# Output projection's second half by node tile, and the first gate units' products split between node tiles 0 and 1 and tile 2

### What is the reference?

```python
x = x + gnn(layernorm(x), edges, ...)      # q, k, v projected twice, masked attention of 16 heads,
                                           # out @ wo.T + bo at the end
x = x + ffn(layernorm(x), ...)

def ffn(x, ...):                           # _tlin(x, w, s) = (x @ w.T) * s; w1, w2: 512 x 1024
    h = silu(_tlin(x, w1_w, w1_s)) * _tlin(x, w2_w, w2_s)
    h = gelu(_tlin(h, h1_w, h1_s))         # h1, h2: 512 x 512
    h = gelu(_tlin(h, h2_w, h2_s))
    return _tlin(h, w3_w, w3_s)            # w3: 1024 x 512
```

### Which lines change?

The second half of the projection goes through all four units for node tile 0, then for tile 1, then for tile 2 (before: units 52 and 53 for all three tiles, then units 54 and 55 tile by tile). Each node tile is transposed by itself: tile 0 behind the projection of tile 1, tile 1 ahead of the last unit of tile 2, tile 2 behind the first gate products. Tiles 0 and 1 are turned into four banks of two features each (256 columns a feature), tile 2 into two banks of four; ScalarE and VectorE write `xt_hi` and `xt_lo` in four pieces and two pieces of 128 x 512 instead of eight of 128 x 384. The first two gate units are multiplied in 32 products of 256 columns (tiles 0 and 1) and 32 of 128 columns (tile 2). Tiles 1 and 2 are each normalised half on ScalarE and half on VectorE. VectorE takes one more low part (`DVE_LOWS` 3 to 4, one less on GpSimd), and its order is new; so is the place of ScalarE's splits of units 60 to 63.

```diff
@@ -55,11 +55,15 @@
 PROB_BANKS = ((5, 6, 2), (4, 5, 6))
 V2_BANKS = ((4, 5, 6), (7, 2, 3))
 TURN_BANKS = (0, 1, 2, 6, 7, 3, 4, 5)
+PAIR_BANKS = (0, 1, 2, 7)
+LAST_BANKS = (3, 5)
+GATE_BANKS = ((4, 6), (2, 3), (0, 1), (2, 3))
+EARLY = 2 * P
 
 
 U_IV, U_Q, U_AT, U_WO, U_F1, U_H1, U_W3, UNITS = 8, 16, 32, 48, 56, 64, 68, 72
 FFN_UNITS = UNITS - U_F1
-DVE_LOWS = 3
+DVE_LOWS = 4
 
 C_BV, C_BQ, C_BK, C_BIQ, C_BIK, C_BIV = 0, 8, 16, 24, 40, 56
 C_S1, C_S2, C_H1, C_H2, C_ALL = 72, 76, 80, 84, 88
@@ -109,7 +113,7 @@
         ve = place("ve", [P, NT], F32, 4)
         sd = place("sd", [P, NT], F32, 4)
         rstd = place("rstd", [P, NT], F32, 4)
-        shift = place("shift", [P, 2], F32, 4)
+        shift = place("shift", [P, NT], F32, 4)
         tmp3 = place("tmp3", [P, NT], F32, 4)
         negmax = place("negmax", [P, 2, NT], F32, 4)
         psums = place("psums", [P, 2, NT], F32, 4)
@@ -288,7 +292,7 @@
 
         def flag_cell(q):
 
-            b = 6 if q == 0 else 4 if q < FFN_UNITS // 2 - 1 else 0
+            b = 6 if q == 0 else 5 if q == 1 else 4 if q < FFN_UNITS // 2 - 1 else 0
             return bank[b][0:1, q:q + 1]
 
         def ffn_ring(u):
@@ -298,6 +302,14 @@
         def ffn_act(n):
 
             return (f_in_hi[:, n], f_in_lo[:, n]) if n < 8 else (w3_in_hi[:, n - 8], w3_in_lo[:, n - 8])
+
+        def turned_pair(p):
+
+            return bank[PAIR_BANKS[p]][:].rearrange("p (f c) -> p f c", f=2)
+
+        def turned_last(h):
+
+            return bank[LAST_BANKS[h]][:].rearrange("p (f c) -> p f c", f=4)
 
         block = ctx.enter_context(nc.Block())
 
@@ -492,35 +504,55 @@
                 act.wait_ge(unit_used, v - (RING - 1) + 1)
                 split_hi(v, slot, count)
 
-            def layernorm(n):
-
-                def deviation(s):
-                    act.wait_ge(ln_step[s], LN_STEPS[s] * n + 1)
-                    nc.scalar.activation(sd[:, s:s + 1], ve[:, s:s + 1], ACT.Sqrt).then_inc(ln_sd[s], 1)
-
-                deviation(0)
-                for s in range(2):
-                    if n == 0 and s == 1:
-                        act.wait_ge(code_nat, 1)
-                        act.dma_start(codes_nat, ncode[:]).then_inc(codes_out, 16)
-                        split_hi(0, 0, 1)
-                        deviation(2)
-                    act.wait_ge(ln_step[s], LN_STEPS[s] * n + LN_STEPS[s])
-                    for hf in (slice(0, HALF), slice(HALF, FEAT)):
-                        nc.scalar.activation(xn[:, s, hf], xs[:, s, hf], ACT.Identity, scale=rstd[:, s:s + 1],
-                                             bias=shift[:, s:s + 1]).then_inc(normed, 1)
-                    if n == 1 or s == 0:
-                        deviation(s + 1)
-                    else:
-                        split_hi(1, 1, 1)
-
-            def turned_hi(n):
+            def deviation(n, s):
+                act.wait_ge(ln_step[s], LN_STEPS[s] * n + 1)
+                nc.scalar.activation(sd[:, s:s + 1], ve[:, s:s + 1], ACT.Sqrt).then_inc(ln_sd[s], 1)
+
+            def normalise_half(s, half):
+                hf = slice(half * HALF, (half + 1) * HALF)
+                nc.scalar.activation(xn[:, s, hf], xs[:, s, hf], ACT.Identity, scale=rstd[:, s:s + 1],
+                                     bias=shift[:, s:s + 1]).then_inc(normed, 1)
+
+            def first_layernorm():
+                deviation(0, 0)
+                act.wait_ge(ln_step[0], LN_STEPS[0])
+                normalise_half(0, 0)
+                normalise_half(0, 1)
+                deviation(0, 1)
+                act.wait_ge(code_nat, 1)
+                act.dma_start(codes_nat, ncode[:]).then_inc(codes_out, 16)
+                split_hi(0, 0, 1)
+                deviation(0, 2)
+                act.wait_ge(ln_step[1], LN_STEPS[1])
+                normalise_half(1, 0)
+                normalise_half(1, 1)
+                split_hi(1, 1, 1)
+
+            def second_layernorm():
+                deviation(1, 0)
+                act.wait_ge(ln_step[0], 2 * LN_STEPS[0])
+                normalise_half(0, 0)
+                normalise_half(0, 1)
+                deviation(1, 1)
+                act.wait_ge(ln_step[1], 2 * LN_STEPS[1])
+                normalise_half(1, 0)
+                for p in range(4):
+                    act.wait_ge(turned, KT + p + 1)
+                    nc.scalar.activation(xt_hi[:, 2 * p:2 * p + 2, 0:EARLY], turned_pair(p), ACT.Copy).then_inc(act_hi, 1)
+                deviation(1, 2)
+                act.wait_ge(ln_step[2], 2 * LN_STEPS[2] + 1)
+                normalise_half(2, 1)
+                for h in range(2):
+                    act.wait_ge(turned, KT + 4 + h + 1)
+                    nc.scalar.activation(xt_hi[:, 4 * h:4 * h + 4, EARLY:NODES], turned_last(h), ACT.Copy).then_inc(act_hi, 1)
+
+            def turned_hi():
                 for f in range(KT):
-                    act.wait_ge(turned, KT * n + f + 1)
+                    act.wait_ge(turned, f + 1)
                     nc.scalar.activation(xt_hi[:, f], bank[TURN_BANKS[f]][:, 0:NODES], ACT.Copy).then_inc(act_hi, 1)
 
-            layernorm(0)
-            turned_hi(0)
+            first_layernorm()
+            turned_hi()
             act.wait_ge(spx_ready, 2)
             nc.scalar.activation(spx[:, 2], spx[:, 1], ACT.Exp).then_inc(sp_act, 1)
             act.wait_ge(sp_act, 1)
@@ -647,12 +679,9 @@
             split_ahead(13, 0)
             ffn_split_hi(U_F1 + 2)
             ffn_split_hi(U_F1 + 3)
+            second_layernorm()
             ffn_split_hi(U_F1 + 4)
             ffn_split_hi(U_F1 + 5)
-            layernorm(1)
-            turned_hi(1)
-            ffn_split_hi(U_F1 + 6)
-            ffn_split_hi(U_F1 + 7)
 
             def hidden_hi(n):
                 act.wait_ge(f_mul, n + 1) if n < 4 else act.wait_ge(f_act, n + 1)
@@ -663,8 +692,11 @@
                 act.wait_ge(unit_used, U_F1 + 2 * j + 1 + 1)
                 if j >= 2:
                     act.wait_ge(f_mul, j - 1)
-                nc.scalar.activation(ffn_g[:, j % 2], bank[2 * (j % 2)][:, 0:NODES], ACT.Silu,
+                nc.scalar.activation(ffn_g[:, j % 2], bank[GATE_BANKS[j][0]][:, 0:NODES], ACT.Silu,
                                      scale=col[:, C_S1 + j:C_S1 + j + 1]).then_inc(f_act, 1)
+                if j == 0:
+                    ffn_split_hi(U_F1 + 6)
+                    ffn_split_hi(U_F1 + 7)
                 ffn_split_hi(U_F1 + 2 * RING + 2 * j)
                 hidden_hi(j)
                 ffn_split_hi(U_F1 + 2 * RING + 2 * j + 1)
@@ -735,12 +767,11 @@
                     nc.vector.tensor_scalar(xn[:, s, hf], xs[:, s, hf], mv[:, s, 0:1], rstd[:, s:s + 1],
                                             ALU.subtract, ALU.mult).then_inc(normed_2, 1)
 
-            def turned_lo(n):
+            def turned_lo():
                 for f in range(KT):
-                    dve.wait_ge(act_hi, 4 * KT * n + f + 1)
+                    dve.wait_ge(act_hi, f + 1)
                     nc.vector.tensor_tensor(xt_lo[:, f], bank[TURN_BANKS[f]][:, 0:NODES], f32(xt_hi[:, f]),
                                             ALU.subtract).then_inc(act_lo, 1)
-
 
             dve.wait_ge(x_sem[0], 16)
             batch_stats(0, (0, 1))
@@ -778,7 +809,7 @@
             nc.vector.tensor_scalar(spx[:, 1], spx[:, 0], -1.0, None, ALU.mult).then_inc(spx_ready, 1)
             dve.wait_ge(spx_ready, 1)
             nc.vector.tensor_tensor(spx[:, 1], spx[:, 1], spx[:, 0], ALU.min).then_inc(spx_ready, 1)
-            turned_lo(0)
+            turned_lo()
             first_split_lo(1)
 
             def compare(u):
@@ -1001,29 +1032,55 @@
             split_ahead(12, 2)
             ffn_split_lo(U_F1)
             check(U_F1)
+            split_ahead(12, 3)
+            ffn_split_lo(U_F1 + 1)
+            check(U_F1 + 1)
             dve.wait_ge(xbo, NT)
             for s in range(NT):
                 residual(0, s)
+            split_ahead(13, 0)
             dve.wait_ge(resid, NT)
             for s in range(NT):
                 batch_stats(s, (0,), False)
-            split_ahead(12, 3)
-            ffn_split_lo(U_F1 + 1)
-            split_ahead(13, 0)
-            check(U_F1 + 1)
             ffn_split_lo(U_F1 + 2)
-            check(U_F1 + 2)
-            for s in range(NT):
+
+            def moments_of(s):
                 residual(1, s)
                 dve.wait_ge(resid, NT + s + 1)
                 batch_stats(s, (1,))
                 moments(1, s)
                 variance(1, s)
-                inverse(1, s, range(LN_STEPS[s] - 1))
-                if s == 0:
-                    flag(0)
-            normalise_nodes(1, 2)
-            turned_lo(1)
+
+            def normalise_half(s, half):
+                hf = slice(half * HALF, (half + 1) * HALF)
+                nc.vector.tensor_scalar(xn[:, s, hf], xs[:, s, hf], mv[:, s, 0:1], rstd[:, s:s + 1],
+                                        ALU.subtract, ALU.mult).then_inc(normed_2, 1)
+
```

(110 more changed lines are left out.)

### Where does the old version spend its time?

The page is one execution under the profiler, slowest core; times in us unless marked ns, Lnnn a source line. Parts: engine busy times, 40 slices in busy tenths (PEclk is TensorE's granted clock), DMA queues, the critical chain, the costliest instruction groups (busy, mean ns, idle before and its releaser), DMA issues.

```text
span 399.1 us, 6111 instructions
## 1 busy us (share of the span) xinstructions
PE 357.0 (89%) x1934; PEld 327.9 (82%) x1934; DVE 293.2 (73%) x772; ACT 207.9 (52%) x366; POOL 202.4 (51%) x170
## 2 busy tenths in 40 slices
PE   6779999999999999901899999999988999899896
PEld 5779998889999999901898988988967787799674
DVE  4967879877677775519676977878877797776836
ACT  3845343343333434401487887887877645754640
POOL 3803777777777778773043344334332100899300
PEclk9698999999999999965699999999999999899999
DMA  7976688684585944560014413423337344151004
GB/s 247 415 238 208 114 239 224 197 251 142 169 202 163 216 128 138 170 184 30 1 54 100 138 55 92 134 65 94 99 99 250 131 150 155 59 162 47 0 2 158
DMA packets 21725, 57.06 MB, mean 143 GB/s; under 512 B 6033, under 2 KB 6225, under 8 KB 21697
## 3 DMA queue, kind: packets, MB, share of 16 engines
q1 hardware_dynamic: 16576, 52.81, 43.6%
q0 software_dynamic: 4016, 3.59, 3.0%
q10 hardware_dynamic: 1104, 0.30, 0.3%
HBM read 50.10 MB, written 3.44 MB: 134 GB/s over the span
## 4 chain that ended last, share of the span: by engine, by line
PE 27%; DMA 19%; DVE 18%; POOL 15%; issue 13%; ACT 6%; DVEq 1%; ACTq 0%; POOLq 0%
POOL table L440 15%; DMA table<-evalue,cell 12%; PE bank L1310 8%; PE bank L1109 6%; DVE prob L887 4%; PE bank L1199 3%; PE bank L1095 3%; PE bank L1345 3%; DMA rows<-codes 2%; DMA table<-diag 2%; PE bank L1176 2%; PE bank L1189 2%; DVE present L948 2%; ACT prob L583 2%; ACT q L577 1%
## 5 line engine op out<-in xcount | busy, mean ns | idle before, releaser
L440 POOL DMA_INDIRECT table<-evalue,cell x96 | 105.8, 1102 | 46.1 <-issue 25.3
L488 ACT ACTIVATE w_hi<-stage 128x1024 fp32r<-128x1024 f32 x56 | 59.0, 1055 | 27.4 <-PE bank L1109 17.8
L458 POOL TENSOR_TENSOR w_lo<-stage,w_hi 128x1024 fp32r<-128x1024 f32 x14 | 33.5, 2396 | 73.6 <-ACT w_hi L488 73.6
L1095 PE MATMUL bank<-xt_hi,w_hi 128*128 128x384 f32 x184 | 62.2, 338 | 2.6 <-DVE w_lo L774 2.6
L1095 PE MATMUL bank<-xt_lo,w_hi 128*128 128x384 f32 x184 | 62.2, 338 | 0.0
L1095 PE MATMUL bank<-xt_hi,w_lo 128*128 128x384 f32 x184 | 62.1, 338 | 0.0
L690 DVE TENSOR_TENSOR w_lo<-stage,w_hi 128x1024 fp32r<-128x1024 f32 x39 | 47.5, 1220 | 5.5 <-ACT w_hi L488 5.5
L583 ACT ACTIVATE prob<-prob,negmax 128x384 f32<-128x384 f32 x48 | 29.2, 610 | 31.1 <-DVE negmax L887 30.9
L792 DVE SCALAR_TENSOR_TENSOR junk<-rows,ecode,later 128x256 bf16<-128x256 f32 (+1 forms) x96 | 41.4, 481 | 4.5 <-DMA rows<-codes 4.5
L1095 PE MATMUL bank<-qk_hi,w_lo 128*128 128x384 f32 x128 | 44.2, 345 | 0.0
L1095 PE MATMUL bank<-qk_hi,w_hi 128*128 128x384 f32 x128 | 44.1, 344 | 0.0
(11 more groups left out here) (153 smaller groups left out, 870.5 us busy)
## 6 DMA issues: line engine op xcount, KB each, us to landing
stage<-in_weights SPq DMA_DIRECT2D x64, 512.0 KB, 3.5
rows<-codes SPq DMA_DIRECT2D x7, 960.0 KB, 8.7
stage_b<-in_weights SPq DMA_DIRECT2D x8, 512.0 KB, 5.5
table<-mask POOLq DMA_DIRECT2D x3, 576.0 KB, 8.2
xs<-in_x SPq DMA_DIRECT2D x3, 512.0 KB, 4.8
table<-evalue,cell POOLq DMA_INDIRECT x96, 4.4
k_hi<-k_hi SPq DMA_DIRECT2D x8, 192.0 KB, 4.3
k_lo<-k_lo SPq DMA_DIRECT2D x8, 192.0 KB, 4.4
```

Of the source, the lines that this page charges most:

```text
L440: pool.indirect_dma_start(out=table, out_offset=bass.IndirectOffsetOnAxis(ap=cell[:, t:t + 1], axis=0), in_=evalue[:, t:t + 1], in_offset= ...
L458: pool.tensor_tensor(w_lo[:, slot], stage[:, slot], f32(w_hi[:, slot]), ALU.subtract).then_inc(lo_ready, 1)
L488: nc.scalar.activation(w_hi[:, slot], stage[:, slot], ACT.Copy).then_inc(hi_ready, 1)
L1095: last = nc.tensor.matmul(dst[:, 0:NODES], wp[:, slot, w], ap[:, a0 + k], start=n == 0, stop=n == last_n)
```

### How long did it take before?

| what | value |
|---|---|
| time, median of 3 runs | 401.05 us (399.66 to 402.44) |
| the profiled execution | 400.83 us, span 399.1 us, mean granted clock 0.951 |
| TensorE busy | 357.0 us (89%), 1934 matmuls |
| VectorE busy | 293.2 us (73%) |
| ScalarE busy | 207.9 us (52%) |
| GpSimd busy | 202.4 us (51%) |
| TensorE waits for tile 2's normalised values (L1082) | 1.15 us |
| the eight transposes of tile 2 | start 340.57, 1.11 us |
| TensorE waits for the first `xt_lo` (L1310) | 0.48 us |
| chain that ended last, from 310 us on | L1310 35.4%, L1109 21.7%, L1345 12.4% |

### What happened to the run time?

The edit cost 1.0% of the run time.

| | before | after |
|---|---|---|
| time, median of 14 runs each | 401.18 us (399.26 to 402.57) | 405.73 us (402.55 to 408.89) |
| ratio, 95% interval | | 1.0104 (1.0081 to 1.0128), or 4.2 us more |
| profiled execution, its span | 400.83 us, 399.1 us | 406.50 us, 404.8 us |
| mean granted clock of the profiled execution | 0.951 | 0.945 |
| TensorE busy, matmuls | 357.0 us, 1934 | 361.6 us, 1966 |

The change makes the kernel about 1% slower. The ratio is worked out without the changed kernel's slowest run (408.89 us, 1.6% above its fastest), so its 4.2 us are not the 4.55 us between the medians. The profiled executions are 5.7 us apart in their spans, more than the medians, so the trace shows a rather bad execution of the changed kernel: one of the seven of its 14 runs whose mean granted clock was 0.941 to 0.948.

What follows compares the result with a forecast made beforehand. VectorE's chain through the second layernorm was taken as the limit; the first gate pair ending 1.5 us later, with GpSimd's lateness absorbed and low clock risks left out, gave 402.6 us, range 399.2 to 406.4.

Steps and rivals of the forecast that it cites:

- The forecast's 1.5 us: First pair of gate units: predicted to end near 351.3 us, 1.5 us later than before.
- a low clock, which was named as a risk: Against the forecast further: a low clock or slower narrow products would cost 2 to 4 us more; no separate chance given.
- VectorE's chain is the limit: Around the second layernorm after the change: VectorE from 319.34 us sets the pace, with tile 2's operands at 347.4 and 348.0.
- new wait for the last projection unit's low part: End of projection: TensorE reaches the last unit at 324.0 us, VectorE's low split is done near 325.8, wait 1.8.
- the split products cost more than the overlap frees: First two gate units: 32 early and 32 narrow products at about 0.12 us each; with VectorE's longer chain they outweigh the overlap.
- a low clock that might vanish: First gate pair before the change: about 1.6 of its 7.24 us is a clock of 0.58, which may vanish.
- GpSimd's later low parts are absorbed: GpSimd's low parts start later after the change; this was taken to be absorbed, with no size given.

### Why was the prediction right, and where it missed?

The forecast was 402.6 us within 399.2 to 406.4, most likely (0.72) within 1% of the time before, and slower rather than faster. The kernel took 405.73 us against 401.18 us before, ratio 1.0104 (1.0081 to 1.0128): in the range, on the forecast side, 3.1 us above its point and just beyond the 1% that was thought most likely (the interval reaches to both sides of 1%). The forecast's 1.5 us were the later end of the first gate pair alone. The rest of the 4.2 us came from a low clock, which was named as a risk and carried the upper end of the range, and from GpSimd, which was put at nothing.

**The main cause.** Cutting 32 products of 384 columns into 32 of 256 and 32 of 128 costs TensorE 1.9 us, more than the overlap with the layernorm frees, and two losses follow behind it. In the profiled executions the changed kernel's first gate pair ends 2.1 us later, its second takes 2.35 us longer at a low TensorE clock, and its hidden layers take 1.4 us longer, where VectorE's subtractions stand beside GpSimd's later ones. The low clock came in half of the runs only. With eight filler transposes in TensorE's last wait and ScalarE's high splits of the third and fourth gate pair moved up, so that GpSimd starts 3 us earlier, the changed kernel came to a ratio of 1.0039 (1.0009 to 1.0069): 2.6 us of its 4.2 came back, and 1.6 us are left.

**That VectorE's chain is the limit: right.** The prediction put the first tile's second residual at 328.9 us and tile 2's at 341.4; they came at 328.54 and 341.04. It named TensorE's new wait for the last projection unit's low part as 1.8 us; it was 1.78. With this low part made earlier in the changed kernel the wait vanished, a wait of 1.7 us for tile 0's normalised values took its place, and the ratio was 1.0121 (1.0079 to 1.0164): no gain, as it must be where another engine sets the pace.

**That the split products cost more than the overlap frees: right, and about right in size.** 32 products of 256 columns and 32 of 128 were put at 0.12 us each; the trace has pitches of 0.120 and 0.111 us, 7.4 us in all against 5.5 us for 32 of 384 at 0.173. The Trainium skill, TensorE: Matmul & The Clock Gate, "LDWEIGHTS (loading the stationary operand)", gives the time of a weight load in ns as its columns divided by 1.2, for 128 columns an estimated 107 ns. The trace agrees, with 0.111 us for products whose 128 moving columns would need half of that by the pitch of 384 columns. In the kernel before, with this split alone, the sum of the checks near the pair's end came 1.6 us later. In the changed kernel the pair's end was forecast 1.5 us later, near 351.3 us (against the 349.6 us that the prediction had for the kernel before this is 1.7). It came at 351.95, and nine narrow products at half clock (0.21 instead of 0.11 us) are 0.9 us of it. Counted from the last attention step to the sum, it is 2.1 us later in this trace, and 1.35 us in the traces that kept the clock in full.

**The low clock: seen, and put in the wrong column.** The prediction took 1.6 us of the old pair for a low clock that might vanish, and kept a new one as a risk outside its sum. The old one was worth less, and the new one came. In the kernel before with only its first gate products split, the granted clock stayed full, and the first of them were paced by VectorE's low parts of the layernorm's result (`xt_lo`), one feature each 0.46 us. So the old low clock lay in part over time that VectorE took anyway. An estimate from that trace's pace and the pitch of 0.173 us puts its cost at about 1.0 us instead of 1.6. In the changed kernel no such cover exists: after the wait of 0.97 us for tile 2's operands and the thin use around it (TensorE busy 1.02 of 2 us from 346 to 348), the granted clock fell to 0.50, the 1.2 GHz level, from 349.7 to 356.5 us, over dense products on the path, and 31 of them took 7.49 us where 5.4 is usual (31 at 0.173). With the wait filled by eight transposes that nobody reads the second pair took 5.99 us instead of 8.27. Seven of the changed kernel's 14 runs had a mean clock of 0.941 to 0.948; of 24 runs with the wait filled, in two kernels, none was under 0.953. It is a loss of some executions, not of all: with only ScalarE's high splits moved up, the profile had a wait as long (0.98 us) and no low clock behind it. So the profile overstates it for the median: the seven runs of the changed kernel with the low clock have a median of 406.4 us, the other seven 404.7 us, and the filler alone brought 0.8 us.

**"GpSimd's later low parts are absorbed": wrong.** The prediction took it that GpSimd's later start would cost nothing. GpSimd started its subtractions at 347.8 us instead of 341.1, since it now waits for ScalarE's high split of unit 60, and was still at them (until 378.4 us) when VectorE had to make the low part of the fourth hidden input. That subtraction took 2.38 us in the changed kernel, 1.24 before, 0.55 with GpSimd's subtractions replaced by memsets of zeros. From the sum of the last gate pair's checks to the end of the hidden layers it was 17.50 us against 16.14 before, and 15.30 against 15.44 with the memsets: 1.5 us of the difference in the traces, though the run times (3.7 us apart with the memsets, 4.2 without) do not size it. The Trainium skill, SBUF — State Buffer, "Who interferes with whom", says that a VectorE instruction with two SBUF inputs contends with a GpSimd instruction that reads SBUF, and not with one that only writes it. The traces agree on the first half: the low part of a hidden input, both of whose operands are in SBUF, is stretched up to 2.8 us beside GpSimd's subtractions. For the second half they have a single case, a subtraction that took 0.56 us wholly beside a memset.

**What stays open.** How the 4.2 us divide exactly between low clock and GpSimd: filler and earlier splits gave 0.8 and 1.7 us alone and 2.6 together, each with an interval of 1.1 to 1.2 us to either side. They are not apart in the runs either, for with the splits earlier alone only 1 of 12 runs had a mean clock under 0.95. The 1.6 us left agree with a first pair that still ends 1.35 us later with the clock in full (38.18 against 36.83 us from the last attention step to the sum), but no run removed that, and no other way to cut the products was tried.

### What carries over to other kernels?

Cutting a stream of products into narrower ones to start some of them early has a price: here products of 128 and of 256 columns had nearly the same pitch (0.111 and 0.120 us), so that each narrow one cost almost as much as one twice as wide. Set that price (here 1.9 us) against the wait that is really there (here 2.0 us) before anything else. Then look past the stretch: follow which helper engine starts later, which of its instructions will stand beside one on the path, and where TensorE's thin use now ends, for a low clock costs less over a stretch that another engine paces (here an estimated 1.0 of 1.6 us) than over a dense one on the path.

### What did the runs show of the hardware?

- A VectorE subtraction of 128 x 384 with both operands in SBUF took 0.55 us alone and up to 2.8 us beside GpSimd subtractions of 128 x 1024 (2.5 us each); wholly beside a GpSimd memset (0.95 us) it took 0.56 us, in the one case on record. Speeding TensorE up by the filler alone made this worse: the hidden stretch went from 17.50 to 18.94 us in the profile.
- Eight transposes of a constant into an unread bank, 1.0 us in a wait of 0.97 us, were followed by a granted clock in full over the next 7 us, where the profile without them had 0.50. Without them 7 of 14 runs had a mean granted clock of 0.941 to 0.948, with them none of 24 was under 0.953.
- An fp32r product of 128 moving columns has a pitch of 0.111 us, one of 256 columns 0.120 us, one of 384 columns 0.173 us, all at full clock.
